# Query and key loads in 8 KB runs, half of them issued by ScalarE, and an early first pass between the top-k calls

**Profiler page.** How to read it: one execution, slowest core, us unless ns; L and a number is a source line. 1 busy time by engine, 2 the same in 40 slices (tenths; PEclk the granted TensorE clock), 3 DMA queues, 4 the chain that set the end, 5 groups by cost and what they waited for, 6 DMA issues and landing times. The chain is left out here.

```text
span 1956.2 us, 25301 instructions
## 1 busy us (share of the span) xinstructions
PE 1344.5 (69%) x9073; PEld 697.0 (36%) x9073; DVE 1248.4 (64%) x3167; ACT 679.0 (35%) x820; POOL 402.0 (21%) x320
## 2 busy tenths in 40 slices
PE   2565667878678777557993746246335989799997
PEld 2233221222122112233662424223323466555665
DVE  6545486687676883665555547799997865534443
ACT  0231315455435665313441313223232222243321
POOL 6112103003010000311101601465564530000000
PEclk9676768899778998667995766667565999899999
DMA  5332420121200011311005351202100410000000
GB/s 165 66 105 40 91 55 20 36 39 52 39 1 20 23 19 26 79 30 40 6 25 88 120 76 29 57 4 47 28 4 20 140 28 1 12 1 11 12 5 18
DMA packets 57936, 82.05 MB, mean 42 GB/s; under 512 B 18598, under 2 KB 29099, under 8 KB 57515
## 3 DMA queue, kind: packets, MB, share of 16 engines
q1 hardware_dynamic: 52148, 66.80, 15.3%
q0 software_dynamic: 3552, 11.54, 2.0%
q10 hardware_dynamic: 2112, 2.10, 0.3%
HBM read 52.38 MB, written 17.26 MB: 36 GB/s over the span
## 5 line engine op out<-in xcount | busy, mean ns | idle before, releaser
L1075 ACT ACTIVATE area<-psum 128x1024 f32<-128x1024 f32 (+1 forms) x352 | 349.2, 1028 | 471.6 <-PE psum L747 397.8
L1357 DVE TENSOR_REDUCE mhalves<-psum 128x2 f16<-128x1024 f32 x256 | 305.8, 1223 | 52.8 <-PE psum L693 49.1
L776 PE MATMUL psum<-area,vreg 128*32 128x512 f32 (+1 forms) x1408 | 218.6, 698 | 9.4 <-ACT area L1075 6.6
L1691 POOL TENSOR_SCALAR cols<-mv 128x8 f32<-128x8 f32 x16 | 3.9, 245 | 912.1 <-DVE mv L1310 911.9
L747 PE MATMUL psum<-qs,kreg 49*128 49x512 f16 (+1 forms) x640 | 136.6, 436 | 77.0 <-DVE mhalves L1357 27.0
L693 PE MATMUL psum<-kreg,qs 49*128 49x512 f16 x512 | 112.4, 440 | 69.7 <-ACT area L1075 33.2
L556 PE MATMUL psum<-wa,ht 128*128 128x256 f32 (+1 forms) x512 | 121.2, 402 | 38.0 <-DVE kreg L1465 21.5
L556 PE MATMUL psum<-ht,wm 128*128 128x512 f16 x576 | 131.8, 391 | 14.2 <-ACT area L1101 8.2
L701 PE MATMUL psum<-kreg,qs 49*128 49x77 f16 (+1 forms) x1024 | 55.0, 254 | 111.6 <-DMA qs<-zrow 80.1
L1359 DVE TENSOR_REDUCE m<-psum 128x8 f16<-128x616 f32 (+1 forms) x96 | 87.7, 930 | 61.6 <-PE psum L701 61.2
L747 PEld LDWEIGHTS psum<-qs,kreg 49*128 49x128 f16 (+1 forms) x640 | 31.6, 101 | 261.7 <-issue 110.0
(11 more groups left out here) (206 smaller groups left out, 2308.8 us busy)
## 6 DMA issues: line engine op xcount, KB each, us to landing
qs<-scratch SPq DMA_DIRECT2D x120, 128.0 KB
scratch<-kreg SPq DMA_DIRECT2D x28, 512.0 KB, 2.8
ht<-onorm SPq DMA_DIRECT2D x288, 32.0 KB, 2.0
kreg<-scratch SPq DMA_DIRECT2D x48, 128.0 KB, 4.6
stage<-in_L_xcond_w_m_dram POOLq DMA_DIRECT2D x12, 256.0 KB, 3.2
stage<-in_L_xcond_e_w_dram POOLq DMA_DIRECT2D x12, 256.0 KB, 3.1
wm<-in_L_xcond_w_ada_dram SPq DMA_DIRECT2D x1, 2304.0 KB, 9.5
x<-in_x_dram ACTq DMA_DIRECT2D x4, 512.0 KB, 5.5
```

The costliest lines, as they stand in the source:

```text
L776: mm = pe.matmul(o[32 * c:32 * c + 32, :], vsf[0:nk, tile_at[vt] + j * DV:tile_at[vt] + j * DV + 32], e[qh][0:nk, j, :], start=(kt == 0), ...
L1075: act.activation(pr[0:nk, n % RP, :], src[0:nk, :], ACT.Exp, scale=SCALE).then_inc(free(("s", a, b, i)), 1)
L1357: dve.tensor_reduce(mhalves[:, p % 2, n, :, t:t + 1], src, AX.X, ALU.max, negate=True).then_inc(free(("p1", a, b, p, u)), 1)
```

**Timings so far.**

- profiled execution: 1958.02 us, span 1956.2 us
- TensorE matmul busy: 1344.5 us (69%)
- VectorE busy: 1248.4 us (64%)
- ScalarE busy: 679.0 us (35%)
- GpSimd busy: 402.0 us (21%)
- granted TensorE clock, mean: 0.798
- key loads from `scratch`, 128 KB each, issue to landing: 4.6 us, median
- 1225 to 1380 us (the first call of t2): VectorE busy 131.36 of 155 us
- 1380 to 1490 us (the second): VectorE busy 105.52 of 110 us

**Task.**

```python
# block 0: x attends to a context of 77 tokens
q = heads(ada_ln(x, cond) @ Wq + bq);  k, v = heads(ada_ln(ctx, cond) @ Wkv + bkv)
x = x + softmax(q @ k.T / 4) @ v @ Wp + bp                      # call x0
# block 1: self-attention, attention to the context, MLP
x = x + gate * (softmax(q1 @ k1.T / 4) @ v1 @ W_proj + b)       # call s1 (1024 keys)
x = x + softmax(q_c @ k_c.T / 4) @ v_c @ W_cproj + b            # call x1 (77 keys)
x = x + gate * (gelu(ln(x) @ W1 + b1) @ W2 + b2)                # m1
# block 2: attention in rolled windows of 128 tokens, top-16 attention, SwiGLU
x = x + gate * (window_attn(ln(x)) @ w_so + b)                  # call w2
s, i = top_k(q @ k.T / 4, 16)                                   # call t2 (77 keys)
x = x + gate * (softmax(s) @ v[i] @ w_co + b)
x = x + gate * ((silu(a) * g) @ w_m2 + b)                       # m2
# block 3: attention to the context, a router over 3 experts, a gate
x = x + g * (sum_e(p_e * expert_e(combined)) @ out_w + b)
```

**Patch.** Four things change. `scratch` has the four head pairs of a channel side by side, so that a load reads 8 KB in a run, where it read four runs of 2 KB; a store becomes two DMAs. In seven of the ten calls the m=1 loads move out of SyncE's program: ScalarE issues them at the start of the call that uses them, ahead of its first step (in the first t2 call after its first copies of scores). The first calls of x0 and w2 and the second of t2 have m=1 from SyncE, and all ten calls have m=0 from SyncE. Between the two t2 calls, four units of the second call's first pass are put into steps 12 to 15 of the first. The steps in `BESIDE` move.

```diff
-    cross = dict(post=2, norm=4, turn=(8, 1), proj=(10, 1), load=14)
-    self_ = dict(post=2, norm=5, turn=(20, 2), proj=(26, 4), load=72)
-    top = dict(post=1, norm=3, turn=(6, 1), proj=(8, 1), load=12)
+    cross = dict(post=0, norm=3, turn=(8, 1), proj=(10, 1), load=13)
+    local = dict(cross, load=15)
+    self_ = dict(post=1, norm=4, turn=(20, 3), proj=(28, 4), load=72)
+    top = dict(post=1, norm=2, turn=(5, 1), proj=(6, 1), load=8)
...
-        ("t2", 0): spread(*chain(top, "t2", 1, (5, 1), ("w2", 1))),
+        ("t2", 0): spread(*chain(top, "t2", 1, (5, 1), ("w2", 1)), (13, 1, [("in", "t2", 1, 1)])),
...
+AHEAD = {("top", "top"): (12, 4)}
+def side_plan():
...
+        if early:
+            first = AHEAD[ATT[CALLS[n - 1][0]]["kind"], kind][0]
+            before = [plan[CALLS[n - 1]][1][first + k] for k in range(early)]
...
+        start, ahead = list(tasks[early:lead]), [[] for _ in range(n_steps)]
+        for row, t in zip(before, tasks):
+            row.append(t)
...
-        scratch = nc.dram_tensor("scratch", [n_split, 2, P, L], F16, kind="Internal").ap()
+        scratch = nc.dram_tensor("scratch", [n_split, 2, 2, D, HP // 2, L], F16, kind="Internal").ap()
...
-                    src = scratch[j, half_, :, 0:n].rearrange("(a two d) n -> two d a n", two=2, d=D)[par]
+                    src = scratch[j, half_, par, :, :, 0:n]
...
+        def loaded(t, a, b, m):
+            return f"{t}in{m}" if ("in", a, 0 if b == "c" else b, m) in flat else f"{t}in{m}_act"
+        def stack_all(eng, a, b, m):
+            if ATT[a]["kind"] in ("self", "win"):
+                stack_in(eng, "k", a, b, m, L)
+            elif b == 0:
+                stack_in(eng, "k", a, "c", m, B * S)
+            stack_in(eng, "q", a, b, m, L)
...
                 if kind == "top":
                     top_side(start)
+                if ("in", a, b, 1) not in flat:
+                    stack_all(act, a, b, 1)
                 for i in range(len(steps_of(kind))):
...
-                sp.dma_start(scratch[j, :, :, 0:n].rearrange("s p n -> p s n"), st[:, j % 2, :, 0:n]
-                             ).then_inc(sem(f"stout{j % 2}"), mark(f"stout{j % 2}", j, by=16))
+                for half_ in range(2):
+                    sp.dma_start(scratch[j, half_, :, :, :, 0:n].rearrange("two d a n -> a (two d) n"), st[:, j % 2, half_, 0:n]
+                                 ).then_inc(sem(f"stout{j % 2}"), mark(f"stout{j % 2}", j, by=16))
...
-                following = [s for s in inside if s[0] == "in" and call_before(*s[1:3]) == (a, b)]
-                for s in following:
-                    bring(*s[1:3], 1)
                 pack(HP - 1)
```

More of the change, by code:

```diff
@@ L123, in chain @@
         return runs
-    early = dict(norm=1, turn=(5, 1), proj=(7, 1), load=13)
+    early = dict(norm=1, turn=(5, 1), proj=(7, 1), load=12)
     BESIDE.clear()
@@ L128, in plan_beside @@
         ("x0", 0): spread(*chain(early, "x0", 1, (0, 1)), (10, 2, [("mods", 1), ("weights", "ada2")])),
-        ("x0", 1): spread(*chain(dict(cross, load=15), "s1", 0, (1, 0), ("x0", 0))),
+        ("x0", 1): spread(*chain(local, "s1", 0, (1, 0), ("x0", 0))),
         ("s1", 0): spread(*chain(self_, "s1", 1, (1, 1), ("x0", 1)), (10, 1, [("weights", "x0")]), (80, 8, [("mods", 2), ("weights", "m1")])),
@@ L134, in plan_beside @@
         ("w2", 0): spread(*chain(early, "w2", 1, (4, 1))),
-        ("w2", 1): spread(*chain(dict(cross, load=15), "t2", 0, (5, 0), ("w2", 0))),
-        ("t2", 0): spread(*chain(top, "t2", 1, (5, 1), ("w2", 1))),
+        ("w2", 1): spread(*chain(local, "t2", 0, (5, 0), ("w2", 0))),
+        ("t2", 0): spread(*chain(top, "t2", 1, (5, 1), ("w2", 1)), (13, 1, [("in", "t2", 1, 1)])),
         ("t2", 1): spread(*chain(top, None, None, (6, 0), ("t2", 0))),
@@ L199, in first_pass_units @@
     return list(range(2))
[L202 to L218, removed]
+CALLS = [(a, b) for a in ATT_ORDER for b in range(B)]
+AHEAD = {("top", "top"): (12, 4)}
+def side_plan():
+    plan, early = {}, 0
+    for n, (a, b) in enumerate(CALLS):
+        kind = ATT[a]["kind"]
+        units, n_steps = len(first_pass_units(kind)), len(steps_of(kind))
+        tasks = [("p1", a, b, p, u) for p in range(HP) for u in range(units)]
+        lead = {"self": units + 5, "cross": 6, "win": 6, "top": 4}[kind]
+        if early:
+            first = AHEAD[ATT[CALLS[n - 1][0]]["kind"], kind][0]
+            before = [plan[CALLS[n - 1]][1][first + k] for k in range(early)]
+        else:
+            before = []
+        start, ahead = list(tasks[early:lead]), [[] for _ in range(n_steps)]
+        for row, t in zip(before, tasks):
+            row.append(t)
+        for i, t in enumerate(tasks[lead:]):
+            ahead[i].append(t)
+        if kind != "top":
+            order = before + [start] * (lead - early) + ahead
+            for p in range(HP):
+                after = (p + 1) * units - 1 + (2 if kind == "self" else 1)
+                row = order[min(after, len(order) - 1)]
+                j = row.index(tasks[after]) + 1 if after < len(tasks) else len(row)
+                row.insert(j, ("t", a, b, p))
+        plan[a, b] = (start, ahead)
+        nxt = ATT[CALLS[n + 1][0]]["kind"] if n + 1 < len(CALLS) else None
+        early = AHEAD.get((kind, nxt), (0, 0))[1] if (a, b) != ("x1", 1) else 0
+    return plan
+SIDE = side_plan()
 def build(nc, ins, out, marks):
@@ L418, in stack_in @@
                 eng.wait_ge(sem("zrow"), 16)
-            name = f"{t}in{m}"
+            name = loaded(t, a, b, m)
             dst_ = qs[:, 4 * m:4 * m + 4, 0:n] if t == "q" else ks[:, 4 * m:4 * m + 4, 0:n]
@@ L680, in attn, with first_pass @@
                 nk = S if kind in ("cross", "top") else P
-                def first_pass(p, u):
+                def first_pass(a, b, p, u):
                     m = p // 4
+                    kind = ATT[a]["kind"]
+                    units = first_pass_units(kind)
+                    nk = S if kind in ("cross", "top") else P
                     if u == 0:
-                        pe.wait_ge(sem(f"qin{m}"), at(f"qin{m}", a, b))
-                        pe.wait_ge(sem(f"kin{m}"), at(f"kin{m}", a, b if kind in ("self", "win") else "c"))
+                        kb = b if kind in ("self", "win") else "c"
+                        pe.wait_ge(sem(loaded("q", a, b, m)), at(loaded("q", a, b, m), a, b))
+                        pe.wait_ge(sem(loaded("k", a, kb, m)), at(loaded("k", a, kb, m), a, kb))
                     k = open_slot(pe, ("p1", a, b, p, u), "third")
@@ L703, in first_pass, with turn @@
                     mm.then_inc(sem(f"full{k}"), 1)
-                def turn(p):
-                    if kind == "self":
+                def turn(a, b, p):
+                    if ATT[a]["kind"] == "self":
                         pe.wait_ge(sem("maxed"), at("maxed", a, b, p))
@@ L718, in side @@
                         if t[0] == "t":
-                            turn(t[1])
+                            turn(*t[1:])
                         else:
-                            first_pass(t[1], t[2])
+                            first_pass(*t[1:])
                 def scores(i, p, qh, kt):
@@ L778, in values @@
                     mm.then_inc(sem("pv"), mark("pv", a, b, i + 1))
-                start, ahead = side_plan(kind)
+                start, ahead = SIDE[a, b]
                 side(start)
@@ L1041, in attn @@
                 nk = S if kind in ("cross", "top") else P
-                start, ahead = side_plan(kind)
+                start, ahead = SIDE[a, b]
                 def top_side(tasks):
-                    for _, p, u in tasks:
+                    for _, a, b, p, u in tasks:
                         n = 2 * p + u
@@ L1054, in top_side, with top_exp @@
                                        ).then_inc(free(("p1", a, b, p, u)), 1)
-                        if n:
-                            top_exp(n - 1)
-                def top_exp(n):
+                        if n or b:
+                            top_exp(b * 2 * HP + n - 1)
+                def top_exp(g):
+                    b, n = divmod(g, 2 * HP)
                     act.wait_ge(sem("topd"), at("topd", a, b, n // 2, n % 2))
@@ L1071, in attn @@
                         top_side(ahead[i])
-                        if ahead[i - 1] and not ahead[i]:
-                            top_exp(2 * HP - 1)
+                        if b == B - 1 and ahead[i - 1] and not ahead[i]:
+                            top_exp(b * 2 * HP + 2 * HP - 1)
                     else:
@@ L1345, in attn, with maxima @@
                 nk = S if kind in ("cross", "top") else P
-                start, ahead = side_plan(kind)
-                def maxima(p, u):
+                start, ahead = SIDE[a, b]
+                def maxima(a, b, p, u):
+                    kind = ATT[a]["kind"]
+                    units = first_pass_units(kind)
+                    nk = S if kind in ("cross", "top") else P
```

(28 more changed lines are left out.)

**Outcome.** New time over old: 1.0248, so slower.

The change made the kernel slower: 2005.20 us median (2003.12 to 2009.69, 4 runs), beside 1955.62 us for the kernel before on the same chip; the ratio is 1.0248 with a 95% interval of 1.0205 to 1.0291. The profiled execution took 2003.12 us with a span of 2001.3 us at a mean granted clock of 0.795 (before 0.798).

What follows compares the result with a forecast made beforehand. At the ten call starts it took SyncE's queue and the transfers behind it as the bound. Gains of 28 (loads), 12 (maxima) and 7 (early units), less 2 (stores), made 45 us: 1912 us, between 1875 and 1946 us.

Steps and rivals of the forecast that it cites:

- ScalarE's queue: At the starts of calls, ScalarE issues loads for some 6 us per call while it would wait for scores anyway; costs little.
- shorter loads: At call starts, 8 KB runs make issuing and landing 2 to 5 us shorter, 3.5 us in each of eight waits, 28 us.
- The most that the loads could give back: TensorE's waits at call starts for the last m=0 load and the rows of maxima, together 124.6 us.
- doubled stores: Each store becoming two DMAs takes some of the gain back, perhaps 2 us.
- The rows of maxima: They go out earlier once m=1 loads leave SyncE: perhaps 12 of the 31.3 us that TensorE waits for them.
- the way to a loss: Two queues share transfer engines, ScalarE delays first exponentials, longer runs land no sooner: about 1975 us; over 1% slower 0.06.
- The early first pass: In the two t2 calls, early units fill VectorE's idle time between the calls, about 7 us gained.
- the moved steps: Moved steps of the projections give a few us more or less.

**Why the prediction was wrong.**

**The cause.** The forecast was a gain of some 45 us, to 1912 us; the kernel became 50 us slower. The new DRAM layout does it: put alone into the kernel before it took 2007 us (ratio 1.0239), and the change without it took 1973 us (1.0047). The largest part of the layout's cost is the store. The layout's store writes 4 groups of 32 rows in one transfer, and in the stretch before the first window call such transfers keep 2 tenths of the transfer engines busy, at about 100 GB/s; the store of 128 rows kept up to 9 tenths busy, at up to 391 GB/s. Narrow stores alone, in the kernel before, cost 1.83% (1994 us), of the 2.39% that the layout costs there. In the change, with loads in 2 KB runs and two transfers for each store, narrow ones took 1996.5 us and wide ones 1978.8 us. That is 0.89 of the 2.01 points between the change without its layout and the change: less than in the kernel before, where all loads come from one queue (see below, on ScalarE's queue).

The Trainium skill, "DMA: Bandwidth & Descriptors", section "Why a DMA increments its semaphore by 16 and not by 1", says that a transfer is spread over the largest number of engines, up to 16, that divides the slowest dimension of both sides as the instruction carries it. By that 4 x 32 rows go on 4 engines of 16 and 128 rows on all 16, and the busy shares of 2 and 9 tenths agree.

**The waits.** A call's m=0 loads cannot start before their store has landed. Ahead of the first window call the four stores took 17.6 us to issue instead of 8.8, because ScalarE could not refill a buffer whose store was still under way (its waits for stores over the whole kernel: 9.2 us before, 32.2 after); TensorE waited 27.0 us instead of 14.7 for the last load.

**The failed step: shorter loads.** The prediction took 3.5 us off each of eight waits for the last load, 28 us, because a load would have a quarter of the pieces. Neither half of that came. Issuing a load of queries took SyncE 426 ns before and 420 after, one of keys 426 and 474 (medians). And the longer runs did not land sooner. With the long runs, stores cut in four and all loads from SyncE, it took 14.7, 15.1 and 15.2 us from the first load's issue to the first matmul at the first self-attention and the two window calls; in the kernel before it took 13.0, 16.1 and 14.2 us. So 3.5 us off each wait was nowhere to be had. The eight waits grew from 93.4 to 131.6 us; with narrow stores alone in the kernel before they were 129.0 us. The earlier trace had a warning: in the stretch before the first window call the loads ran with 9 tenths of the engines busy at 131 to 143 GB/s, a third of the stores' best rate, and after the change they ran at 131 to 164 GB/s. What holds a load at that rate no run shows; the length of its reads did not. (The most that the loads could give back, put at 124.6 us, is 124.7 us by its four rows.)

The Trainium skill, "SBUF — State Buffer", section "Door 1: The DMA port swizzle", says that a transfer's rate depends on how many of 16 ports its partitions reach, and its table puts partitions 0 to 15 on 4 ports. A load here fills 16 partitions, a store reads 128; the 131 GB/s of the loads beside the 391 GB/s of the stores agree in direction, but no run here moved the loads to other partitions, so that this is the reason is not shown.

**The mis-sized term: the stores.** They stood in the sum with 2 us lost, for doubled stores. Each issue rose from 378 to 558 ns (medians), for twice as many, and the narrow landing behind it was missing altogether. With narrow stores alone the kernel before went from 1962.4 to 1994.1 us, 31.7 us by the medians; that is larger than any term of the sum.

**ScalarE's queue: right in one half.** The rows of maxima, freed from SyncE's m=1 loads, were to give 12 us; TensorE's waits for them fell by 13.6 us, and by 10.0 us with the layout of before. ScalarE's own time was to cost little, and its busy time did not move (679.0 and 679.4 us). What was priced only as the way to a loss came true in part: the loads of two queues go through the same busy transfer engines. With the layout of before, ScalarE issued the m=1 loads 2.9 us ahead of SyncE's m=0 loads at the first self-attention, TensorE's wait there went from 13.3 to 25.3 us, and all waits of that kind from 93.4 to 114.2 us. This took back more than the maxima gave; the change without its layout ended 0.47% above the kernel before. In the change as made this cost does not show: its slow stores hold back ScalarE's loads too, which come 5.3 us after SyncE's there. Its waits at the first self-attention and the second window call are those of the layout alone. That the queue is what costs rests on the timelines; no run took it out alone.

**The early first pass: no gain.** 7 us were expected between the top-k calls. From the first matmul of these calls to the start of their last transposes of scores it was 261.7 us before and 263.1 us after (1236.84 to 1498.56 us, and 1277.56 to 1540.66 us), and 262.1 us in the change without its layout, so the slow stores are not what took the gain. VectorE's waits for the moves into `ht` at the boundary went (from 4.7 to 0.5 us over the first 258 us of these calls), and VectorE waited 6.7 us for ScalarE on a projection's evacuation instead.

**What stays open.** Four kernels lead from the change without its layout to the change, one thing at a time: 1.0047 with one wide store, 1.0081 with two wide, 1.0170 with two narrow, 1.0248 with 8 KB runs on top. Only the step from two wide to two narrow stores is clear of the intervals, 17.7 us by the medians. The first and the last step are within or at the edge of them, so a cost of the second store and of the long runs themselves is possible but not shown, and no view told how the long runs would cost. Stores cut into four wide transfers cost only 0.64% in the kernel before, but left 1.99% in the change, with 8 KB runs in both. Most of that difference lies at the first self-attention and the second window call, where ScalarE's loads were issued ahead of SyncE's and TensorE waited 27.7 and 26.6 us instead of 15.3 and 16.2; what the moved steps add is not separated.

**What to carry to other kernels.**

Before a DRAM layout is changed for the sake of one side, write out the other side's transfer as it is issued: a small outermost dimension there, 4 in the stores here, left the transfer engines 2 tenths busy. Look at the busy share of the engines and the GB/s in the very stretch of the wait: with 9 tenths busy, as here, longer runs did not raise the rate, and a second queue brought first what was wanted last. Price what stands ahead of a wait in its chain, the store here, before the transfer that the wait names.

**What the runs showed of the hardware that was not expected.**

- A store of 512 KB ran at about 100 GB/s as two transfers of 4 x 32 rows, and at up to 391 GB/s as one of 128 rows; with two transfers in either case, four stores were issued in 17.55 us as 4 x 32 rows and in 8.65 us as 128 rows.
- Issuing a load of queries took as long for 16 runs of 8 KB (420 ns) as for 64 runs of 2 KB (426 ns), but 594 ns for 64 runs of 2 KB out of rows with 64 more elements.
- Ahead of the first window call loads into 16 partitions ran at 131 to 164 GB/s with 9 tenths of the transfer engines busy, in runs of 2 KB (before) and of 8 KB (after).
- With wide stores, m=1 loads that ScalarE issued up to 2.9 us ahead of SyncE's m=0 loads went with a wait of 25.3 us at the first self-attention, where it was 13.3 us with one queue.
